# Last block's first scores moved ahead of block 14's second output projection, diagonal copies shared anew, first x in four transfers

### Which function is being tuned?

```python
x = x + attn(layernorm(x)); x = x + ffn(layernorm(x))

def attn(x):                                    # H = 16, D = 32
    proj = lambda W, b: (einsum('nse,fe->nsf', x, W) + b).reshape(n, s, h, d).transpose(0, 2, 1, 3)
    Q, K, V = proj(Wq, bq), proj(Wk, bk), proj(Wv, bv)
    attn = softmax(einsum('nqhd,nkhd->nhqk', Q, K) / sqrt(D))
    out = einsum('nhql,nlhd->nqhd', attn, V).reshape(n, s, e)
    return einsum('nse,fe->nsf', out, Wo) + bo

def ffn(x):
    gate = softmax(x @ Wg)
    top_val, top_idx = top_k(gate, 2)
    top_w = top_val / (sum(top_val) + 1e-09)
    return sum of (x @ We[e]) * top_w over the two chosen experts e
```

### What does the change do?

- In iteration 14 TensorE makes the scores of block 15's first half before `project_out(14, 1)` and no longer after it.
- In VectorE's `final_iteration` the maxima and shifted scores of the first half stand first; the sums stand between the two statistics of block 14; `apply2` stands behind the transposes of V and of the weights and behind a copy of one diagonal piece, which VectorE now does in both halves (ScalarE two, VectorE one, GpSimd one).
- In ScalarE's `final_iteration` the exponentials stand before the square root, and the diagonal copies before the `keep_chunk`s.
- GpSimd waits for the lists of block 13 before the last block's weights.
- The first block of x is loaded in four transfers of 256 KB with a semaphore each, and its statistics begin with the first.

```diff
 # SyncE, at the start
-        load_x(0)
+        for t in range(TPB):
+            sp.dma_start(xin[:, t, :], x[0:BLK, :].rearrange("(p a) e -> p a e", a=NA)[:, t, :]).then_inc(x0_in[t], 16)
         sp.dma_start(ident[:, :], identity).then_inc(id_in, 16)
-        sp.wait_ge(x_in, 16)
+        sp.wait_ge(x0_in[TPB - 1], 16)
 # ScalarE
-            if c == (1 if known(b) and b == NB - 1 and u == 1 else NC - 2):
+            if c == (1 if known(b) and b == NB - 1 else NC - 2):
                 op.then_inc(diag_act, 1)
...
         def final_iteration(b, r):
+            exponentials(b, 0)
             root2(r)
-            exponentials(b, 0)
-            keep_chunk(r, 0)
-            keep_chunk(r, 1)
-            keep_chunk(r, 2)
-            keep_chunk(r, 3)
-            for c in range(NC - 1):
-                put(b, 0, c)
+            put(b, 0, 0)
+            put(b, 0, 1)
+            for c in range(C):
+                keep_chunk(r, c)
             exponentials(b, 1)
             gate_exponentials(r)
             upper_a(b, 0)
 # GpSimd
         def iteration(b, projects, routes, normalises):
+            if known(b) and b == NB - 1:
+                pool.wait_ge(listed, 16 * TPB * TOPK * (NB - 2))
             weights(b, 0)
 # VectorE
         def statistics1(b):
-            dve.wait_ge(x_in, b * 16 + 16)
+            if not (known(b) and b == 0):
+                dve.wait_ge(x_in, b * 16)
             for t in range(TPB):
+                if known(b) and b == 0:
+                    dve.wait_ge(x0_in[t], 16)
                 chain.step(dve.bn_stats(stats1[:, t, :], xin[:, t, :]))
...
+        def copy_diagonal(b, u):
+            on = slice((NC - 2) * W, (NC - 1) * W)
+            dve.wait_ge(wtsT_done, b * NU + u + 1)
+            dve.wait_ge(pv_ready, b * NU + u)
+            dve.tensor_copy(diag[on, :, NC - 2, :], wtsT[on]).then_inc(diag_dve, 1)
+
         def final_iteration(b, r):
+            maxima(b, 0)
+            shift(b, 0)
             add(r, 1, 0)
             add(r, 1, 1)
             statistics2(r, 2)
+            sums(b, 0)
             statistics2(r, 3)
             variances2(r)
-            maxima(b, 0)
-            shift(b, 0)
-            apply2(r)
-            sums(b, 0)
             transpose_v(b, 0)
             transpose_weights(b, 0)
+            copy_diagonal(b, 0)
+            apply2(r)
             maxima(b, 1)
             shift(b, 1)
             score_experts(r)
...
             transpose_weights(b, 1)
-            on = slice((NC - 2) * W, (NC - 1) * W)
-            dve.wait_ge(wtsT_done, NB * NU)
-            dve.tensor_copy(diag[on, :, NC - 2, :], wtsT[on]).then_inc(diag_dve, 1)
+            copy_diagonal(b, 1)
 # TensorE
         def times_v(b, u):
-            if known(b) and b == NB - 1 and u == 1:
-                pe.wait_ge(diag_dve, 1)
+            if known(b) and b == NB - 1:
+                pe.wait_ge(diag_dve, u + 1)
...
             if known(b) and b == NB - 1:
-                scores(b, 0, 0, OCT)
                 scores(b, 1, 0, OCT)
                 for c in range(C):
                     transpose2(r, c)
...
             if projects:
                 project(p, 9, OUTS)
+            if known(b) and b == NB - 2:
+                scores(NB - 1, 0, 0, OCT)
             if attends:
                 project_out(b, 1)
```

More of the change, by code:

```diff
@@ L336, in mixing_stage @@
     x_in = sem("x_in")
+    x0_in = [sem(f"x0_in{t}") for t in range(TPB)]
     ln1 = sem("ln1")
```

### What does the profiler show before the change?

How to read it: one execution, slowest core, us unless ns; L and a number is a source line. 1 busy time by engine, 2 the same in 40 slices (tenths; PEclk the granted TensorE clock), 3 DMA queues, 4 the chain that set the end, 5 groups by cost and what they waited for, 6 DMA issues and landing times.

```text
span 1401.5 us, 31191 instructions
## 1 busy us (share of the span) xinstructions
PE 1360.1 (97%) x10480; PEld 1120.0 (80%) x10481; DVE 891.9 (64%) x2237; ACT 555.6 (40%) x967; POOL 480.8 (34%) x338
## 2 busy tenths in 40 slices
PE   6999999999999999999999999969999999999996
PEld 5888888888888888888888888757788888888885
DVE  5558676585675766767658575587687555555553
ACT  4436355364553644545536355342232111111110
POOL 3012232322322233222232232334475444444443
PEclk9999999999999999999999999989999999999998
DMA  6866766769687676676675766749898888888886
GB/s 224 226 164 175 234 180 213 212 196 271 199 239 217 187 241 202 190 227 166 220 219 172 232 192 178 223 150 294 216 284 173 171 170 162 168 165 160 167 168 79
DMA packets 208025, 277.62 MB, mean 198 GB/s; under 512 B 16416, under 2 KB 115104, under 8 KB 205088
## 3 DMA queue, kind: packets, MB, share of 16 engines
q1 hardware_dynamic: 178096, 206.52, 51.7%
q0 software_dynamic: 29808, 69.49, 22.8%
HBM read 133.01 MB, written 142.93 MB: 197 GB/s over the span
## 4 chain that ended last, share of the span: by engine, by line
PE 90%; DMA 2%; DVE 2%; issue 2%; SPq 1%; ACT 1%; POOL 1%; POOLq 0%; DVEq 0%
PE p_pr L1268 37%; PE p_sc L1661 16%; PE p_gp L1320 11%; PE p_pr L1661 8%; PE p_sc L1284 5%; PE p_pv L1304 4%; PE p_pv L1640 3%; PE p_gp L1250 3%; DMA s_ex_x<-xs_scratch 2%; PE p_pr L1640 1%; PE p_pv L1342 1%; PE p_sc L1360 1%; PE p_gp L1342 1%; POOL xs_scratch L739 1%; SPq L1495 0%
## 5 line engine op out<-in xcount | busy, mean ns | idle before, releaser
L1268 PE MATMUL p_pr<-s_xT,s_w_split 128*128 128x512 f32 x2304 | 544.1, 393 | 0.3 <-ACT s_outs L567 0.3
L1268 PEld LDWEIGHTS p_pr<-s_xT,s_w_split 128*128 128x128 f32 x2304 | 428.9, 188 | 94.3 <-issue 6.1
L1541 POOL DMA_INDIRECT out<-s_ex_y,s_row_of x135 | 215.4, 1596 | 216.7 <-issue 115.1
L1661 PE MATMUL p_sc<-s_w_hi,s_ex_xT 128*128 x720 | 246.9, 404 | 0.4 <-DVE s_w_lo L1087 0.3
L721 POOL TENSOR_TENSOR s_wts<-s_wts,s_total 128x1024 f32<-128x1024 f32 x32 | 75.6, 2364 | 438.5 <-DVE s_total L821 438.5
L739 POOL DMA_INDIRECT xs_scratch<-s_xn,s_slot x128 | 128.7, 1006 | 194.3 <-DVE s_slot L955 156.5
L1320 PE MATMUL p_gp<-s_wo,s_a_split 128*128 128x512 f32 x744 | 173.8, 389 | 2.5 <-DVE s_a_split L844 2.5
L1320 PEld LDWEIGHTS p_gp<-s_wo,s_a_split 128*128 128x128 f32 x744 | 139.6, 188 | 31.9 <-DVE s_a_split L844 2.9
L1661 PEld LDWEIGHTS p_sc<-s_w_hi,s_ex_xT 128*128 128x128 f32 x720 | 135.7, 189 | 27.8 <-issue 1.2
L1560 ACT CAST s_ex_xT<-p_pv 128x512 fp32r<-128x512 f32 x90 | 52.8, 587 | 227.0 <-PE p_pv L1640 227.0
L1661 PE MATMUL p_sc<-s_w_lo,s_ex_xT 128*128 x360 | 140.9, 391 | 0.0
(11 more groups left out here) (184 smaller groups left out, 1740.9 us busy)
## 6 DMA issues: line engine op xcount, KB each, us to landing
s_ex_x<-xs_scratch SPq DMA_DIRECT2D x135, 260.0 KB, 3.3
s_xin<-x SPq DMA_DIRECT2D x16, 1024.0 KB, 6.2
q_scratch<-s_outs SPq DMA_DIRECT2D x64, 256.0 KB, 6.2
s_q<-q_scratch SPq DMA_DIRECT2D x64, 256.0 KB, 4.7
k_scratch<-s_outs SPq DMA_DIRECT2D x64, 256.0 KB, 5.1
s_kdi<-k_scratch SPq DMA_DIRECT2D x64, 256.0 KB
v_scratch<-s_outs SPq DMA_DIRECT2D x64, 256.0 KB, 3.5
s_v<-v_scratch SPq DMA_DIRECT2D x64, 256.0 KB, 4.6
```

The costliest lines, as they stand in the source:

```text
L1268: mm = pe.matmul(pr[:, o % 2, :], w_split[:, sp_, w, c, f:f + P], xT[:, mp, c, :], start=(n == 0), stop=(n == 3 * C - 1))
L1541: pool.indirect_dma_start(out, bass.IndirectOffsetOnAxis(row_of[:, r:r + 1].bitcast(U32), 0), yout[:, r % Y_RING, :], None, compute_op=ALU ...
L1661: mm = pe.matmul(fo[r % PR_RING], xT[:, r % PR_RING, s_, c, :], w.rearrange("p e m -> p (e m)"), start=(k == 0), stop=(k == 3 * C - 1))
```

### How long did it take before?

| | before |
|---|---|
| Median of three runs | 1403.61 us |
| The profiled execution's own time | 1403.33 us |
| Its span, mean granted clock | 1401.5 us, 0.992 |
| PE busy | 1360.1 us (97%) |
| DVE, ACT, POOL busy | 891.9, 555.6, 480.8 us |
| PE's first wait (first transposes, for the first normalised x) | 10.5 us |
| PE waits of iteration 15: for shifted scores, for diagonal copies, for the two splits of the attention's result | 2.8, 4.4, 2.5 and 3.4 us |
| PE waits for tiles of x in the expert stage | 4.0 us in four |
| Granted clock from 905 to 912.5, 912.5 to 925, 925 to 935 us | 1.00, 0.77, 0.95 |

### What happened to the run time?

Change in run time: +0.36%.

| | before | changed |
|---|---|---|
| Median | 1403.69 us (6 runs, 1402.75 to 1405.29) | 1409.08 us (6 runs, 1406.62 to 1411.09) |
| Ratio to before, 95% interval | | 1.0036 [1.0026, 1.0046] |
| The profiled execution's own time, span | 1403.33, 1401.5 us | 1411.09, 1409.3 us |
| Mean granted clock | 0.992 | 0.988 |
| PE busy | 1360.1 us | 1361.8 us |

The change is slower, by 0.36%. The profiled execution of the changed kernel was the slowest of its six, so stretches are compared and not the two spans.

A forecast was written before the change was run, and what follows sets the result against it. The prediction took TensorE (97% busy) to bound the kernel, with the change acting only at its two seams. Start and iteration 15 summed to -0.3 + 1.3 = +1.0 us, 1404.6 us, range 1401.6 to 1406.6.

The forecast's parts named there:

- its normalising operations were to move from 911.16 to about 916.1 us: Iteration 15, VectorE: sums (2.0), transposes of V and weights (2.4) and a diagonal copy (0.7) ahead of `apply2` delay it.
- The transposes of block 14 with their copies and logits were to take another 4 to 5 us: Iteration 15: transposes wait some 7 us, then this span; `times_v(15, 0)` starts near 922.5 us, where it started at 921.64.
- the forecast of 1.3 us lost in this iteration: Iteration 15: second sums end 1 to 2 us later, V's transpose at 925.34 us and all behind follow: 1.3 us lost.
- A further table load of 1.28 us between the last copy and the second exponentials: ScalarE, iteration 15: order exponentials, square root, exponentials costs this load; second exponentials move from 921.56 to about 923.5 us.
- TensorE's wait of 2.8 us removed, block 14's second output projection 2.1 us later: Early scores' effect before iteration 15: block 14's last add begins near 907.6 us instead of 905.51.
- The diagonal copies, ready near 916.6 us, were to gain nothing: Iteration 15: diagonal copies ready near 916.6 us bring no gain, as `times_v(15, 0)` starts only near 922.5 us.
- A warmer clock in `times_v(15, 0)` cannot mend this: Iteration 15: `times_v(15, 0)` took 3.64 us at the lower level; warmth cannot recover the 1.3 us, sums coming last.
- 0.3 us gained at the start: Start of kernel: statistics end about 1.5 us sooner, but V's weights land at 19.46 us, leaving 0.3 us gained.
- the 0.9 us that were to be left at the first projection: Start: Q's weights still come at 10.6 us and ScalarE splits their first piece before xT, leaving about 0.9 us.

### Why was the prediction wrong?

The forecast was 1404.6 us, +1.0 over before, with a range up to 1406.6; measured were 1409.08 us against 1403.69, a ratio of 1.0036 [1.0026, 1.0046]. The direction was right, the size too small. The kernels with one part altered, named below, are compared with the kernel before as it ran beside them (1404.27 us, and 1404.16 us for two of them), and "the stretch" is the time from the end of the last projection of Q, K and V to the start of the last block's first output projection.

**The main cause.** In the last block's iteration the second layernorm of block 14 (`apply2`) and the copies of its transposes were put behind the work on the last block's weights: `apply2` behind the first half's sums, V's transpose, the weights' transpose and a diagonal copy on VectorE, the four copies (`keep_chunk`) behind two diagonal copies on ScalarE. TensorE, whose next work in its list is the transposes of these normalised rows, stood idle for 10.5 us. With both orders put back, and the early scores, the new sharing of the diagonal copies, the exponentials ahead of the square root, GpSimd's wait for block 13's lists and the four transfers kept, the kernel took 1404.58 us against 1404.27, ratio 1.0001 [0.9991, 1.0010]: nothing is left of the loss. The stretch took 27.95 us before, 33.23 us with the change, and 27.72 us with the orders back.

**The step that failed: with the sums, the transposes of V and of the weights and a copy ahead of `apply2`, its normalising operations were to move from 911.16 to about 916.1 us.** They began at 919.94 us. The sum counted V's transpose at its 1.2 us and took V as there. It was not: the last piece of V was still stored to memory until 908.6 us and loaded until 915.3 us, and VectorE waited 2.84 us for it. Before, V's transpose stood behind `apply2` and the sums, at 914.97 us, without a wait; its loads had been issued between 906.77 and 909.15 us and took 3.0 to 5.1 us.

```profile
906.77 2.38 SPq L427 DMA_DIRECT2D s_v<-v_scratch  x4
DMA to landing us min/median/max: 3.0/4.4/5.1
...
912.35 1.55 PE L1342 MATMUL p_gp<-s_ident,s_xn 128*128 128x128 f32 x8
...
914.97 1.24 DVE L838 STREAM_TRANSPOSE s_v<-s_v 128x1024 f32<-128x1024 f32 x1
```

An operation that is moved sooner must be checked against the transfer that feeds it. These rows of the kernel before would have told of a wait, though not of its whole size: the last load was issued at 908.7 us and took at most 5.1 us, so V was there by about 913.8 us (an estimate from these rows), 1.3 us after VectorE came to it in the changed kernel (912.47 us). The rest is that the last store of V took 7.3 us in the changed kernel's profile, from 901.34 to 908.61 us; before, it was issued at 900.92 us and the loads behind it could go at 906.77 us. Why it took longer stays open.

With V's transpose moved behind `apply2` and all else as changed, TensorE's wait fell to 7.6 us, that stretch from 33.23 to 30.70 us and the time to 1407.14 us (ratio to before 1.0023 [1.0013, 1.0032]). So V is 2.5 us of the 5.3 us that the stretch grew; without it VectorE still waited 1.08 us for GpSimd to finish the weights, a wait that the forecast did not count either. (In the changed kernel `apply2` came 3.8 us later than forecast: 2.8 us of V, 0.5 us of the start, and 0.5 us of one small operation held up, on which see the last section.)

**The transposes of block 14 with their copies and logits were to take another 4 to 5 us: too short.** That span came from the kernel before, where TensorE came to them without a pause. Even with V out of the way TensorE had stood 7.6 us, and came back at the lower of its two clock levels (1.2 of 2.4 GHz, granted 0.50 from 917 to 924 us in that kernel, and from 920 to 925 us in the changed one): its first eight transposes took 2.61 us for 1.55, and from the first transpose to the end of the last copy it took 6.5 us (917.33 to 923.80) for 4.4 (912.35 to 916.75). Not all of it is owed to the long idle time: with the orders put back, behind an idle time of 2.4 us, the first eight took 2.04 us at the full clock, held up by the pace of the rows, and the span took 6.0 us, with 0.52 granted from 915 to 918 us. This part, too, lies ahead of the second exponentials, so the forecast of 1.3 us lost in this iteration was short by some 1.5 us without V, and by 4 with it.

**A further table load of 1.28 us between the last copy and the second exponentials: right, but a part only.** It was there (926.75 us, 1.28 us), and the second exponentials began at 928.04 us, for 923.5 forecast. With the table loaded in ScalarE's idle time the kernel took 1408.31 us, ratio 1.0024 [1.0012, 1.0035], and the stretch shrank by 0.9 us, of which 0.3 us are V landing sooner in that profile. With V's transpose moved as well, the early load took another 1.2 us off the stretch; that kernel took 1405.91 us, ratio 1.0009 [1.0000, 1.0019]. Its stretch was still 1.6 us longer than before, which is left for `apply2` behind the sums, the weights' transpose and the copy. The Trainium skill's page "ScalarE: Activation LUTs", section "What ACT_TABLE_LOAD costs", gives 1283 ns for the load, and the trace agrees; the further 1380 ns of drain that it adds are not seen here, as the load began 0.02 us behind the end of the copy ahead of it and the exponential 0.01 us behind the load's end.

**TensorE's wait of 2.8 us removed, block 14's second output projection 2.1 us later: right.** The last add came 2.7 us later, of which 0.5 us are the start's. The early scores brought nothing that the time shows: with the orders put back the wait for shifted scores is gone and one of 2.4 us for the normalised rows stands in its place.

**The diagonal copies, ready near 916.6 us, were to gain nothing: right in outcome.** They ended at 919.8 us, behind the late V, and `times_v(15, 0)`, at 927.02 us, no longer waited for them. There is a second reason. With the orders put back it still waited 2.3 us for them and began 21.0 us into the stretch for 21.8 us before, but the output projection behind it began after 27.7 us for 28.0, as the second sums come last there: their exponentials began at 922.75 us, right behind both the second shifted scores (to 922.61 us) and the second table load (to 922.73 us).

**A warmer clock in `times_v(15, 0)` cannot mend this: right.** It took 1.95 us for 3.64 before, and VectorE came to the split of its result only at 932.28 us, behind the second sums and V's second transpose.

**The order is a pair.** With `apply2` alone put back, the time was 1408.01 us, ratio 1.0030 [1.0020, 1.0040]: ScalarE stood 8.3 us at the diagonal copies with the copies of the transposes behind them, and TensorE's wait moved there (6.8 us). Here the cure of one engine's list was none while the other's still held its new order.

**0.3 us gained at the start: not confirmed.** With the four transfers alone the kernel took 1404.38 us against 1404.27, ratio 0.9998 [0.9989, 1.0008]. The mechanism was the one named, that V's weights, not x, end last at ScalarE. But the forecast let the weights come when they came before. The last of the four pieces landed at 6.17 us for 5.62, and the weights, issued behind it, came later: ScalarE began on Q's first piece at 11.09 us for 10.60 and on V's at 19.80 for 19.49. Of the 0.9 us that were to be left at the first projection 0.5 us were there (14.71 for 15.24 us), and behind V's weights none; the projection of block 15 ended 0.5 us later in the changed kernel's profile and 0.65 us later with the transfers alone. That is inside the interval of the times.

What stays open: the changed kernel's profile shows one microsecond more in its two last output projections (14.1 us for 13.1), and it is the profile of the slowest of six runs. The kernel with both V's transpose and the table load moved shows 15.9 us in an execution of 1405.87 us, so this sum varies without the loss. Whether that microsecond is there in the median run can't be told from one profile.

### What carries over to other kernels?

Before moving an operation sooner in an engine's list, look up when its input lands, and not only how long the operation takes: everything behind it in the list inherits that wait. Ask of each reordering which engine has nothing else to do meanwhile; here it was TensorE, and its first work behind 10.5 us of idle time, until about 925 us, ran at the lower clock. Where two engines' lists were reordered together, undo them together.

### What did the runs show of the hardware?

- A VectorE product of 128 x 4 elements, both inputs in SBUF, took 0.67 us for the 0.16 to 0.17 us that it takes elsewhere. It began at 918.64 us and ended at 919.31, where GpSimd's copy, from 917.74, ended at 919.29; the same in the three other kernels that have it beside that copy, and 0.16 to 0.17 us in those where it stands clear of it. GpSimd's copy in turn took 1.55 us beside VectorE's copy, and 1.03 us in the first half of the kernel before, where VectorE's copy was not there (1.56 us in its second half, where it was). The Trainium skill's page "SBUF — State Buffer", section "Who interferes with whom", says that a VectorE instruction with two SBUF inputs contends with a GpSimd one that reads SBUF; the 0.67 us agree.
- Four transfers of 256 KB of the same megabyte landed their last piece 0.55 us later than one transfer of 1 MB (6.17 for 5.62 us), and the statistics could begin on the first piece 1.6 us sooner (4.05 for 5.64).
- Which of two output projections, some 12 us apart, ran in part at the lower clock changed between profiles of kernels with the same code in this iteration: 5.74 and 7.33 us in the kernel before, 7.35 and 5.73 us with the four transfers alone. Their sum was 13.1 us in six of eight profiles, and 14.1 and 15.9 us in the other two.
